# Turning half of K by DMA transposes of its 16-bit halves, instead of by TensorE

### What is the reference?

```python
h = layernorm(x, ln_g, ln_b)
q = (h @ Wq).reshape(B, S, H, DH).transpose(0, 2, 1, 3)
k = (h @ Wk).reshape(B, S, H, DH).transpose(0, 2, 1, 3)
v = (h @ Wv).reshape(B, S, H, DH).transpose(0, 2, 1, 3)
q = l2norm(q) * q_scale
k = l2norm(k) * k_scale
logits = jnp.einsum('bhid,bhjd->bhij', q, k) * QK_SCALE
logits = jnp.where(causal, logits, NEG_INF)
attn = jax.nn.softmax(logits, axis=-1)
out = jnp.einsum('bhij,bhjd->bhid', attn, v)
out = out.transpose(0, 2, 1, 3).reshape(B, S, H * DH) @ Wo
h = layernorm(out, ln_g, ln_b)
gate = jax.nn.softmax(h @ gate_w + gate_b, axis=-1)
hid = jax.nn.gelu(jnp.einsum('bsd,edf->bsef', h, w1) + b1)
exp_out = jnp.einsum('bsef,efd->bsed', hid, w2) + b2
moe = jnp.einsum('bse,bsed->bsd', gate, exp_out)
return layernorm(moe, ln_g, ln_b)
```

### What was edited?

For every sequence but the first, K of pairs 0 to 3 (quarters 0 and 1) is no longer turned by TensorE. ScalarE makes its high half `Kh` and VectorE its low half `Kl` from `raw` before the turning, both 16-bit with positions on partitions, and SyncE issues DMA transposes of 128x128 blocks of them into `KTh` and `KTl`: eight of the high halves and eight of the low ones for a sequence. ScalarE makes both high halves at the end of the heads' stage. Q of all pairs and K of pairs 4 to 7 are still turned by TensorE. The load of x three sequences ahead is issued between the high and the low transposes.

```diff
--- before.py
+++ after.py
@@ -36,6 +36,9 @@
 KO, KOA = 17, 2
 KE = 9
 KC = 5
+KT = T * 16
+KD = 2
+NU = NL - KD
 
 
 def build(nc, x, a_log, b, c, dt_w, dt_b, conv_w, conv_b, ln_g, ln_b, Wq, Wk, Wv, q_scale, k_scale,
@@ -112,6 +115,8 @@
         QTl = sb("QTl", [P, NP, SEQ], F16)
         KTh = sb("KTh", [P, NP, SEQ], F16)
         KTl = sb("KTl", [P, NP, SEQ], F16)
+        Kh = sb("Kh", [P, T, HD], F16)
+        Kl = sb("Kl", [P, T, HD], F16)
         Vx = sb("Vx", [P, T, H, VW])
 
         mxn = sb("mxn", [P, T, 2, P])
@@ -199,6 +204,10 @@
          c_vec, dt_ready, tanh_done, a_done, scan_done, y_done,
          y_tr, e_vec, e_root, xb_done, xy_done) = (sems[n] for n in names)
 
+        kt_high = [sem(f"kt_high{p}") for p in range(NP)]
+        kt_low = [sem(f"kt_low{p}") for p in range(NP)]
+        k_hi = sem("k_hi")
+
         def tiles(ap):
             return ap.rearrange("(t p) d -> p t d", p=P)
 
@@ -251,6 +260,14 @@
         def y_bank(s):
             return S2[:, 1, 0:SEQ] if s == LAST else O[0][:, 0:SEQ]
 
+
+        def turned(s, n):
+
+            return n + 1 if s == 0 else NL + (s - 1) * NU + (n // 2 if n < 4 else n - 2) + 1
+
+        def turn_bank(s, n):
+
+            return J[n // 2] if s > 0 and n < 4 else J[n % 2]
 
         def step_bank(s):
             return U[1][:, 0:SEQ] if s == 0 else J[1][:, 0:SEQ]
@@ -276,6 +293,20 @@
             def store_out(s):
                 sp.wait_ge(e_vec, (s + 1) * KE)
                 sp.dma_start(tiles(out[s]), fin[:, :, :]).then_inc(fin_free, 16)
+
+            def turn_keys(s, quarter, low):
+
+                if quarter == 0 and not low:
+                    sp.wait_ge(st_ready, s * NP)
+                if low:
+                    sp.wait_ge(t_lo, s * NL + 2 * quarter + 2)
+                else:
+                    sp.wait_ge(k_hi, (s - 1) * KD + quarter + 1)
+                src, dst, done = ((Kl, KTl, kt_low) if low else (Kh, KTh, kt_high))
+                for p in (2 * quarter, 2 * quarter + 1):
+                    for t in range(T):
+                        sp.dma_start_transpose(dst[:, p, t * P:(t + 1) * P], src[:, t, p * P:(p + 1) * P]
+                                               ).then_inc(done[p], 16)
 
             def load_w1(half):
                 if half == 1:
@@ -304,14 +335,21 @@
                 load_w1(0)
 
             def body(i, older, old, new, newer):
-                if newer:
-                    load_x(i + 2)
+                if not old:
+                    load_x(2)
                 if not old:
                     load_w1(1)
                 if old:
                     load_xres(i)
                 if older:
                     store_out(i - 2)
+                if new:
+                    for quarter in range(KD):
+                        turn_keys(i + 1, quarter, False)
+                    if newer and i + 3 <= LAST:
+                        load_x(i + 3)
+                    for quarter in range(KD):
+                        turn_keys(i + 1, quarter, True)
 
             def tail():
                 store_out(LAST - 1)
@@ -370,8 +408,10 @@
                 quarter, kind = divmod(n, 2)
                 half = quarter // 2
                 pe.wait_ge(unit, s * NJ + half * 4 + kind * 2 + 2)
-                if n < 2 and s > 0:
-                    pe.wait_ge(v_done, s * 2 * T + 3 + n)
+                if s > 0 and n < 4:
+                    pe.wait_ge(v_done, s * 2 * T + 3 + n // 2)
+                elif s > 0:
+                    pe.wait_ge(t_lo, s * NL + (1, 3, 5, 6)[n - 4])
                 elif n < 2:
                     pe.wait_ge(qk_raw, NJ - 1 + n)
                 else:
@@ -379,13 +419,19 @@
                 for a in range(2):
                     c0 = ((2 * quarter + a) % 4) * P
                     for t in range(T):
-                        last = tr(J[n % 2][:, (a * T + t) * P:(a * T + t + 1) * P],
+                        last = tr(turn_bank(s, n)[:, (a * T + t) * P:(a * T + t + 1) * P],
                                   raw[:, chunk(t, kind, half), c0:c0 + P], ident[:, :])
                 last.then_inc(t_ready, 1)
 
             def scores_for_max(s, p):
 
-                pe.wait_ge(t_hi, s * NL + 2 * (p // 2) + 2)
+                if s == 0:
+                    pe.wait_ge(t_hi, 2 * (p // 2) + 2)
+                elif p >= 2 * KD:
+                    pe.wait_ge(t_hi, turned(s, 2 * (p // 2) + 1))
+                else:
+                    pe.wait_ge(t_hi, turned(s, 2 * (p // 2)))
+                    pe.wait_ge(kt_high[p], s * KT)
                 if p == 0:
                     from_one(pe, ex_done, s * NP)
                     from_one(pe, wo_copied, s)
@@ -432,6 +478,8 @@
                     pe.wait_ge(v_done, 2 * T)
                 else:
                     pe.wait_ge(ex_done, s * NP + p - 1)
+                if s > 0 and p < 2 * KD:
+                    pe.wait_ge(kt_low[p], s * KT)
                 if p == 4 and s > 0:
                     pe.wait_ge(o_vec, (s - 1) * KO + 8)
                 if p == 6 and s > 0:
@@ -637,7 +685,8 @@
                 for m in range(NE + 2):
                     if new and m in TURN_AT:
                         turn_qk(i + 1, TURN_AT[m])
-                        turn_qk(i + 1, TURN_AT[m] + 1)
+                        if TURN_AT[m] >= 2 * KD:
+                            turn_qk(i + 1, TURN_AT[m] + 1)
                     if m == 0:
                         output(i)
                     if old and m == 1:
@@ -716,13 +765,22 @@
             def high(s, n):
 
                 quarter, kind = divmod(n, 2)
-                act.wait_ge(t_ready, s * NL + n + 1)
                 p = 2 * quarter
                 if kind == 0:
-                    fn(QTh[:, p, :], J[n % 2][:, 0:SEQ], ACT.Copy, scale=wcol[:, p:p + 1])
-                    fn(QTh[:, p + 1, :], J[n % 2][:, SEQ:2 * SEQ], ACT.Copy, scale=wcol[:, p + 1:p + 2]
+                    act.wait_ge(t_ready, turned(s, n))
+                    bank = turn_bank(s, n)
+                    fn(QTh[:, p, :], bank[:, 0:SEQ], ACT.Copy, scale=wcol[:, p:p + 1])
+                    fn(QTh[:, p + 1, :], bank[:, SEQ:2 * SEQ], ACT.Copy, scale=wcol[:, p + 1:p + 2]
                        ).then_inc(t_hi, 1)
-                else:
+                elif s > 0 and quarter < KD:
+                    half, c0 = quarter // 2, quarter % 2 * 2 * P
+                    act.wait_ge(unit, s * NJ + half * 4 + (2 if half == 1 else 4))
+                    from_one(act, kt_high[p], (s - 1) * KT)
+                    from_one(act, kt_high[p + 1], (s - 1) * KT)
+                    fn(Kh[:, :, p * P:(p + 2) * P], raw[:, 4 * half + 1:4 * half + 4:2, c0:c0 + 2 * P], ACT.Copy
+                       ).then_inc(k_hi, 1)
+                else:
+                    act.wait_ge(t_ready, turned(s, n))
                     fn(KTh[:, p:p + 2, :].rearrange("p a q -> p (a q)"), J[n % 2][:, :], ACT.Copy).then_inc(t_hi, 1)
 
             def copy_max(s, g):
@@ -857,15 +915,18 @@
                     gate_exps(i - 1)
                 if new:
                     copy_v(i + 1, 2)
+                if new:
+                    high(i + 1, 1)
                 decay(i, 14)
-                decay(i, 15)
                 if new:
                     copy_v(i + 1, 3)
                 copy_ot(i, NP - 1)
                 if new:
                     norm_qk(i + 1, 1)
                     high(i + 1, 0)
-                    high(i + 1, 1)
+                decay(i, 15)
+                if new:
+                    high(i + 1, 3)
                 with_gelu_and_tanh()
                 for m in range(NE + 2):
                     if not old and m == 1:
@@ -880,7 +941,8 @@
                         with_gelu_and_tanh()
                     if new and m > 0 and m in TURN_AT:
                         high(i + 1, TURN_AT[m])
-                        high(i + 1, TURN_AT[m] + 1)
+                        if TURN_AT[m] >= 2 * KD:
+                            high(i + 1, TURN_AT[m] + 1)
                     if old and 1 <= m < NE:
                         gelus(i - 1, m)
                     if new and m == 8:
@@ -1078,13 +1140,22 @@
             def low(s, n):
 
                 quarter, kind = divmod(n, 2)
-                dve.wait_ge(t_hi, s * NL + n + 1)
                 p = 2 * quarter
+                if s == 0 or kind == 0 or quarter >= KD:
+                    dve.wait_ge(t_hi, turned(s, n))
                 if kind == 0:
-                    V.scalar_tensor_tensor(QTl[:, p, :], J[n % 2][:, 0:SEQ], wcol[:, p:p + 1], QTh[:, p, :],
+                    bank = turn_bank(s, n)
+                    V.scalar_tensor_tensor(QTl[:, p, :], bank[:, 0:SEQ], wcol[:, p:p + 1], QTh[:, p, :],
                                            ALU.mult, ALU.subtract)
-                    V.scalar_tensor_tensor(QTl[:, p + 1, :], J[n % 2][:, SEQ:2 * SEQ], wcol[:, p + 1:p + 2],
+                    V.scalar_tensor_tensor(QTl[:, p + 1, :], bank[:, SEQ:2 * SEQ], wcol[:, p + 1:p + 2],
```

(7 more changed lines are left out.)

### What did one profiled run look like?

How to read it: one execution, slowest core, us unless ns; L and a number is a source line. 1 busy time by engine, 2 the same in 40 slices (tenths; PEclk the granted TensorE clock), 3 DMA queues, 4 the chain that set the end, 5 groups by cost and what they waited for, 6 DMA issues and landing times.

```text
span 1119.2 us, 27578 instructions
## 1 busy us (share of the span) xinstructions
PE 1077.0 (96%) x10435; PEld 913.8 (82%) x10435; DVE 959.2 (86%) x2546; ACT 779.7 (70%) x1772; POOL 278.1 (25%) x328
## 2 busy tenths in 40 slices
PE   4886999999999999999999999999999999999997
PEld 1664888888888888888888888888888888888897
DVE  8879898898988989898898989889898888988763
ACT  5783958768595876859677594867759587685653
POOL 2240313214031231404123140412403132140200
PEclk9896999999999999999999999999999999999999
DMA  7010000000000000000000000000000000000000
GB/s 210 7 39 10 2 11 7 1 16 1 11 7 11 6 1 11 6 11 6 1 16 2 11 7 11 6 1 16 2 11 6 11 7 6 6 6 1 7 2 10
DMA packets 18722, 14.60 MB, mean 13 GB/s; under 512 B 2408, under 2 KB 16160, under 8 KB 18592
## 3 DMA queue, kind: packets, MB, share of 16 engines
q1 hardware_dynamic: 17680, 12.76, 3.9%
q10 hardware_dynamic: 912, 0.09, 0.1%
HBM read 10.75 MB, written 2.10 MB: 11 GB/s over the span
## 4 chain that ended last, share of the span: by engine, by line
PE 90%; DVE 4%; issue 3%; ACT 2%; POOL 1%; SPq 0%; DMA 0%; POOLq 0%; DVEq 0%; ACTq 0%
PE O L565 19%; PE O L468 14%; PE S L484 5%; PE U L547 5%; PE U L548 5%; PE U L549 5%; PE J L382 5%; PE S L449 4%; PE J L343 4%; PE U L449 4%; PE S L404 4%; PE J L345 3%; PE J L344 3%; PE S L400 3%; PE O L475 2%
## 5 line engine op out<-in xcount | busy, mean ns | idle before, releaser
L777 ACT ACTIVATE hid<-U,b1c 128x256 f32<-128x256 f32 x512 | 200.9, 475 | 174.2 <-PE U L549 174.0
L565 PE MATMUL O<-w2s,hid 128*128 128x128 f32 x2048 | 251.0, 276 | 0.0
L565 PEld LDWEIGHTS O<-w2s,hid 128*128 128x128 f32 x2048 | 238.6, 192 | 2.9
L928 POOL TENSOR_SCALAR_AFFINE_SELECT P<-P 128x512 f32<-128x512 f32 x128 | 85.2, 666 | 618.4 <-ACT P L750 618.3
L468 PEld LDWEIGHTS O<-Vx,P 128*128 128x128 f32 x1536 | 188.0, 191 | 30.2 <-issue 10.4
L468 PE MATMUL O<-Vx,P 128*128 128x66 f32 x1536 | 188.6, 273 | 3.7 <-POOL P L928 2.0
L1198 DVE TENSOR_TENSOR_SCAN st<-aexp,u 128x256 f32<-128x256 f32 x256 | 178.1, 696 | 1.1 <-ACT aexp L762 0.9
L920 POOL TENSOR_TENSOR raw<-raw,nr 128x512 f32<-128x512 f32 x124 | 132.4, 1095 | 135.4 <-DVE nr L1066 135.4
L1208 DVE SCALAR_TENSOR_TENSOR y<-st,bc,y 128x256 f32<-128x256 f32 x240 | 133.2, 555 | 8.6
L547 PE MATMUL U<-h2h,w1h 128*128 128x256 f16 x480 | 130.8, 273 | 0.0
L548 PE MATMUL U<-h2l,w1h 128*128 128x256 f16 x480 | 130.8, 273 | 0.0
(11 more groups left out here) (204 smaller groups left out, 2053.9 us busy)
## 6 DMA issues: line engine op xcount, KB each, us to landing
xin<-in_L_attn_x SPq DMA_DIRECT2D x16, 128.0 KB, 2.1
xres<-in_L_attn_x SPq DMA_DIRECT2D x16, 128.0 KB, 2.4
hid<-in_L_ffn_w SPq DMA_DIRECT2D x2, 1024.0 KB, 6.6
out_dram<-fin SPq DMA_DIRECT2D x16, 128.0 KB, 1.8
raw<-in_L_ffn_Wq SPq DMA_DIRECT2D x1, 512.0 KB, 4.6
raw<-in_L_ffn_Wk SPq DMA_DIRECT2D x1, 512.0 KB, 5.9
raw<-in_L_ffn_Wv SPq DMA_DIRECT2D x1, 512.0 KB, 6.8
wos<-in_L_ffn_Wo SPq DMA_DIRECT2D x1, 512.0 KB, 11.0
```

Source lines behind the costliest of these rows:

```text
L565: last = mm(O[e % 2][:, t * P:(t + 1) * P], hid[:, e % 2, m, t * P:(t + 1) * P], w2s[:, e * FC + m, :], start=(m == 0), stop=(m == FC - 1))
L777: fn(hid[:, e % 2, f % FC, :], U[q % 2][:, m * SEQ:(m + 1) * SEQ], ACT.Gelu_apprx_tanh, bias=b1c[:, f:f + 1], scale=1.0 / WS).then_inc(gel ...
```

### What were the times without the change?

| | before |
|---|---|
| time, median of 3 runs | 1120.94 us (1120.79 to 1124.52) |
| profiled execution, its own time | 1120.9 us |
| span in its profile | 1119.2 us |
| PE busy (matmuls) | 1077.0 us, 96% |
| DVE busy | 959.2 us, 86% |
| ACT busy | 779.7 us, 70% |
| POOL busy | 278.1 us, 25% |
| granted TensorE clock, mean | 0.986 |
| DMA, mean | 13 GB/s |

### Faster or slower?

Slower: a run takes 0.66% more time than it did.

| | before | after |
|---|---|---|
| median time | 1120.87 us (4 runs) | 1128.41 us (1127.36 to 1129.89, 4 runs) |
| span of the profiled execution | 1119.2 us | 1125.6 us |
| PE busy (matmuls) | 1077.0 us, 96% | 1069.5 us, 95% |
| ACT busy | 779.7 us, 70% | 781.0 us, 69% |

The ratio after to before is 1.0066, with a 95% interval of 1.0051 to 1.0081. The kernel became 7.5 us slower, although TensorE has 120 transposes less to do (10435 instructions became 10315).

What follows compares the result with a forecast made beforehand. The prediction took TensorE to bound the kernel; its removed 13 us turn into a wait for ScalarE, and 15 x 0.4 us of delay add 6 us, giving 1126 us, range 1111 to 1145.

Steps and rivals of the forecast that it cites:

- TensorE bounds the kernel: TensorE heads the chain with 90%; eight transposes fewer in 15 sequences save 0.87 us each, 13 us if nothing else ends last.
- ScalarE is only about 0.2 us from being last: Ahead of the first score matmul for the maxima, ScalarE's copy of the output projection has only about 0.2 us to spare.
- One more copy costs 0.48 us there: A second 128x512 high-half copy ahead of ScalarE's copy of the output projection takes about 0.48 us, starting the scores 0.4 us later.
- TensorE idles over a microsecond: Ahead of the first scores, TensorE, 0.87 us ahead through its removed transposes, waits over a microsecond for ScalarE's copy.
- The sum of +6 us: Over 15 sequences, 0.4 us of delay each adds 6 us; the removed 13 us of TensorE work become a wait.
- The DMA transposes fit: On SyncE's queue, each 32 KB transpose should land in time if issuing one costs under about 1.5 us.
- The way to the other side: A shorter SBUF copy and slack in ScalarE's run let TensorE keep two thirds of its gain: 1112 us; over 0.5% faster 0.22.

### Why was the prediction right?

The main cause: the change put a second 128x512 copy of K into an unbroken run of ScalarE's work that ends with its copy of the output projection. TensorE needs that copy before the first scores for the maxima. The run grew from 6.57 to 7.12 us, the scores came 0.42 us later in each sequence, and TensorE's saving turned into a wait. With that one copy put behind the copy of the output projection, and the DMA transposes left as they were, 1128.41 us became 1123.19 us and a sequence took 66.16 us instead of 66.63 (66.20 before the change).

- TensorE bounds the kernel, and eight of its transposes are worth 0.87 us a sequence, 13 us in all, if nothing else ends last. This is right in size. With that copy and two decay exponentials moved out of ScalarE's run the kernel took 1109.10 us, and a sequence 65.35 instead of 66.20 us. The 0.85 us are the measure of it. That the time, too, fell by about 12 us is in part luck: in the profiles the first output projection came 3.7 us earlier than in the kernel before, and the last one 1.9 us further behind the one before it.
- ScalarE is only about 0.2 us from being last ahead of these scores. It was 0.13 us: the scores start 0.55 us after the copy's start when they wait for it, and started 0.68 us after it. The kernel before with three quarters of the same transposes left out (0.65 us a sequence), and nothing added, took 1120.35 us, ratio 0.9989: a sequence gained 0.10 us.
- One more copy costs 0.48 us there and delays the scores by 0.4 us. The copy cost 0.55 us and the delay was 0.42 us. The 0.4 doesn't follow from the prediction's own terms: 0.48 less 0.2 of slack is 0.28 us, and from 603.66 to 604.0 are 0.34 us. That it hit was rounding up, made good by a copy that cost more and a slack that was smaller than said. The kernel before with such a copy into an unused tile took 1125.88 us, ratio 1.0037 and 0.38 us more a sequence, with no change to TensorE's work or to the DMAs.
- TensorE idles over a microsecond ahead of the scores. The sum of the waits was right and the place only in part: 0.86 us of wait stand ahead of the scores and about 0.25 us ahead of the output projection, which waits for ScalarE's copy of the last head pair's output. The prediction did not see the second one. From the last projection of V to the scores TensorE takes 8.01 us after, 7.59 before and 6.73 in the kernel of 1109.10 us.
- The sum of +6 us: of the 15 distances between output projections 14 grew by 0.40 us on average, the last by 0.60, and the profiled spans differ by 6.4 us. The medians differ by 7.5 us; the last microsecond is within the spread of the runs and is not explained.
- The DMA transposes fit if issuing one costs SyncE under 1.5 us. This held. An issue took 1.2 us in the median and about 1.36 us in a burst, a landing 2.4 us. By these figures the first pair had landed near 671.9 us (668.11 + 1.36 + 2.4, an estimate), 2.7 us before the scores, and none of TensorE's waits is put down to a DMA transpose. With all of them left out the kernel took 1129.93 us.
- The way to the other side, 1112 us by slack in ScalarE's run, did not come. TensorE waited for the copy in 14 sequences, 0.86 us each, and 1109 us were reached only with 1.27 us taken out of ScalarE's run (7.12 to 5.85 us).

The Trainium skill, Perfetto Trace Analysis, section Identifying the Most-Contended Engine, says to optimise first the engine with the highest occupancy, and to judge TensorE's headroom by its weight loads rather than by its matmuls. Here TensorE's matmuls are busy for 96%, its weight loads for 82% and VectorE for 86%, and TensorE heads the chain with 90%; yet relieving it alone of 0.65 us a sequence brought 0.10 us. The same page of the Trainium skill, section Optimization Strategies under Optimizing DMA Performance, says to work on the engines that block the critical path when the matmul engine waits; the run of 1109.10 us agrees with that. The Trainium skill, Advanced Engine Details and Errata, section X-Bar Transpose (TRN2), calls transpose DMAs as fast as regular ones. For these small blocks the trace differs: the time to landing is close (2.4 us beside 2.1 us for a plain load), but for 32 KB instead of 128 KB, and an issue takes 1.2 us instead of 0.37.

### What carries over to other kernels?

Before work is taken from the busiest engine, look for the first instruction behind it that also waits for another engine, and subtract that engine's finish from the busiest one's: the difference (0.13 us here) is all that the removal can bring. The share of busy time doesn't show it, since ScalarE was busy for 70% of the span and yet ran without a gap for the 7 us that mattered. A copy that an offload needs belongs behind the last thing that the relieved engine waits for; and an interchange that frees nothing by itself (1123.51 us without the offload) can be what an offload needs (1109.10 us with it).

### What did the runs show of the hardware that was not expected?

A DMA transpose of a 128x128 block of 16-bit values from SBUF to SBUF holds the issuing engine for long. This is its line in the kernel after, with the shortest, median and longest duration in ns, and the DMAs' time to landing:

```profile
L308 SPq DMA_TRANSPOSE KTh<-Kh x120: 1094/1232/2269, 74.5 to 1010.0; - x120
L308 SPq DMA_TRANSPOSE KTl<-Kl x120: 1113/1233/2401, 97.9 to 1020.9; - x120
...
DMA to landing us min/median/max: 2.2/2.4/4.5
```

A plain load takes 0.37 us to issue (line 286). Sixteen transposes hold SyncE for some 22 us of each 66.6.

The granted clock of TensorE fell in the last sequence of some executions. These are the stretches of 5 us (busy time of PE, PEld, DVE, ACT and POOL, then granted clock, DMA share and GB/s) of the kernel after with the second high half of K made behind the copy of the output projection:

```profile
1050.00:1055.00 5.00, 3.87 (x30) 3.45 (x29) 2.30 (x6) 1.69 (x5) 1.45 (x3) 0.90 0.00 0
1055.00:1060.00 5.00, 4.69 (x23) 3.54 (x23) 2.69 (x8) 3.12 (x9) 0.00 (x0) 0.50 0.01 3
```

and of the kernel before with six of the eight transposes left out:

```profile
1050.00:1055.00 5.00, 3.79 (x31) 3.13 (x29) 2.53 (x8) 1.61 (x5) 0.87 (x2) 1.00 0.00 0
1055.00:1060.00 5.00, 4.58 (x40) 4.33 (x41) 4.15 (x10) 4.82 (x13) 0.00 (x0) 1.00 0.01 3
```

In the first one the clock is at the lower level, 1.2 GHz, through the second stretch, and the last output projection starts 64.15 us after the one before it; in the other one it stays at 2.4 GHz, and the distance is 61.71 us. The two fences are not at quite the same place of the work. In the 5 us that start 54 us after the output projection before (1050.0 and 1049.3 us) TensorE is busy for 3.87 us in both kernels, while the clock is 0.90 in the first and 1.00 in the other, so what decides is open. The fall is worth 2.4 us between these two, and it stands in four of the profiles: in the first of them, in the kernel after without its DMA transposes, and in the two kernels with the decay exponentials moved. That makes differences of 2 to 3 us between medians of this kernel poor evidence; the distance of bodies, which repeats to 0.01 us in most of them, is the better measure.
